# A pointwise pipeline over four chunks, small-tile convolutions, and part of a norm's statistics on ScalarE

## The diff under test

The pipeline now goes over 8 quads of four chunks. The first convolution writes four banks (0 to 3) in one go, from all four slices of 32 rows; the second writes its result into the same banks, as four 64 x 64 products for two chunks where a block-diagonal 128 x 128 matrix served before; the odd banks hold the two images of a pair in swapped halves in between. Of the four band banks of a chunk three still go to bn_stats; the fourth (bank 7) goes to ScalarE, which sums it and its square in two activations around a shift. The head merges the two kinds of statistics.

```diff
-    DUOS = PAIRS * CHUNKS // 2
-    UNITS = BANDS
+    ALLQ = PAIRS * QUADS
+    UNITS = BANDS // 2
...
+            def second_done(u):
+                p, k, j = u // CHUNKS, u % CHUNKS, u % QUAD
+                dve.wait_ge(pw2_done, u // 2 + 1)
+                nc.vector.scalar_tensor_tensor(... in0=bank[j] ...).then_inc(h2_ready, 1)
+            def band_statistics(u):
+                for e in range(UNITS):
+                    dve.wait_ge(band_done, u * UNITS + e + 1)
+                    for r in range(2 - e):
+                        nc.vector.bn_stats(b_stats[:, 2 * e + r, u, :], bank[4 + e * 2 + r][:, :])\
+                            .then_inc(band_seen, 1)
...
+            for v in range(ALLQ + 1):                       # VectorE
+                if v == 0:
+                    for n in range(QUAD):
+                        second_done(n)
+                    continue
+                for n in range(QUAD):
+                    u = (v - 1) * QUAD + n
+                    band_statistics(u)
+                    if n < 2 and v < ALLQ:
+                        second_done(v * QUAD + 2 * n)
+                        second_done(v * QUAD + 2 * n + 1)
...
+            def first(v):                                   # TensorE
+                if v >= 1:
+                    pe.wait_ge(h2_ready, v * QUAD)
                 for s in range(2):
-                    for jj in range(2):
-                        lo = (side * 2 + jj) * SUB
-                        for b in range(2):
-                            last = nc.tensor.matmul(bank[jj][b * C:(b + 1) * C, :], pw1s[lo:lo + SUB, ...], ...)
+                    for b in range(2):
+                        for j in range(QUAD):
+                            m = b ^ (j % 2)
+                            last = nc.tensor.matmul(bank[j][m * C:(m + 1) * C, :],
+                                                    pw1s[j * SUB:(j + 1) * SUB, 2 * p + b, s, :], ...)
-                    nc.tensor.matmul(bank[2 + n][:, :], pw2[:, :], mid[:, d % 2, n, :], ...)
+            def second(v, n):
+                pe.wait_ge(mid_ready, v * 2 + n + 1)
+                for r in range(2):
+                    for o in range(2):
+                        m = r ^ o
+                        last = nc.tensor.matmul(bank[2 * n + o][m * C:(m + 1) * C, :],
+                                                pw2[r * C:(r + 1) * C, r * C:(r + 1) * C],
+                                                mid[r * C:(r + 1) * C, 2 * n + o, :], start=True, stop=True)
+            def bands(u):
+                pe.wait_ge(h2_ready, u + 1)
+                for e in range(UNITS):
+                    if u >= 1:
+                        pe.wait_ge(band_seen, 3 * (u - 1) + 2 + e)
+                        if e == 1:
+                            pe.wait_ge(band_summed, u)
...
+            for v in range(ALLQ + 1):
+                if v < ALLQ:
+                    first(v)
+                for n in range(QUAD):
+                    if v >= 1:
+                        bands((v - 1) * QUAD + n)
+                    if v < ALLQ and n < 2:
+                        second(v, n)
...
+            def band_sums(u):                               # ScalarE
+                act.wait_ge(band_done, (u + 1) * UNITS)
+                nc.scalar.activation(bank[7][:, :], bank[7][:, :], ACT.Identity, bias=b_shift[:, 0:1],
+                                     accum_out=b_sums[:, 0, u:u + 1]).then_inc(sums_step, 1)
+                act.wait_ge(sums_step, u + 1)
+                nc.scalar.activation(bank[7][:, :], bank[7][:, :], ACT.Square,
+                                     accum_out=b_sums[:, 1, u:u + 1]).then_inc(band_summed, 1)
+            for v in range(ALLQ + 1):
+                for n in range(QUAD):
+                    if v < ALLQ and n < 2:
+                        mid_gelu(v, n)                      # two chunks
...
+                    if v >= 1:
+                        band_sums((v - 1) * QUAD + n)
... head:
-            for e in range(2):
-                last = nc.vector.bn_aggr(bmv[:, e, :], b_stats[:, e, :, :])
+            nc.vector.bn_aggr(bmv[:, 0, :], b_stats[:, 0:2, :, :].rearrange("p r u s -> p (r u) s"))
+            nc.vector.bn_aggr(bmv[:, 1, :], b_stats[:, 2, :, :])
+            ... one reduce_sum and nine operations on 128 x 1 or 128 x 2, most waiting for the one before
```

More of the change, by code:

```diff
@@ L110, in sweep_block_kernel @@
             taps = whole.enter_context(nc.sbuf_tensor("taps", [P, SWEEPS * SHIFTS, P], F32, side="right"))
[L111 to L114, removed]
+            b_stats = first.enter_context(nc.sbuf_tensor("b_stats", [P, 3, PAIRS * CHUNKS, BNF], F32, side="right"))
+            b_sums = first.enter_context(nc.sbuf_tensor("b_sums", [P, 2, PAIRS * CHUNKS], F32, side="right"))
+            b_shift = first.enter_context(nc.sbuf_tensor("b_shift", [P, 1], F32, side="right"))
+            middle(nc, sem, kern, z, z_stats, pw1q, parq, pw2, c2, b_stats, b_sums, b_shift,
+                   pcol, matrix, bank, taps)
+            head(nc, sem, x, x1s, z, c2, b_stats, b_sums, b_shift, pcol, matrix, bank, gn2_scale, gn2_bias)
         sweeps(nc, sem, x1s, out, taps, gn2_scale, gn2_bias, bank)
@@ L291, in _, with middle @@
                                          bias=zbias[:, q:q + 1]).then_inc(z_done, 1)
-def middle(nc, sem, kern, z, z_stats, pw1q, parq, pw2, c2, b_stats, pcol, matrix, bank, sweep_taps):
+def middle(nc, sem, kern, z, z_stats, pw1q, parq, pw2, c2, b_stats, b_sums, b_shift,
+           pcol, matrix, bank, sweep_taps):
     QUAD = 4
     QUADS = CHUNKS // QUAD
-    DUOS = PAIRS * CHUNKS // 2
-    UNITS = BANDS
+    ALLQ = PAIRS * QUADS
+    UNITS = BANDS // 2
     SUB = 32
@@ L315, in middle @@
         mean_w = sb("mean_w", [P, P])
-        mid = sb("mid", [P, 2, 2, CHUNK])
+        mid = sb("mid", [P, QUAD, CHUNK])
         mv = sb("bn1_mv", [P, 2])
@@ L326, in middle @@
         lshift = sb("ln_shift", [P, B, 2])
-        lbias = sb("ln_biasc", [P, PAIRS])
+        lbias = sb("ln_biasc", [P, PAIRS, 2])
         epst = sb("mid_eps", [P, 1])
@@ L361, in middle @@
         band_seen = sem("band_seen")
+        band_summed = sem("band_summed")
+        shift_ready = sem("shift_ready")
+        sums_step = sem("sums_step")
         def window(p, t, rows, r0, lo=0, hi=P):
@@ L448, in _ @@
             dve.wait_ge(ln_bias, 1)
-            nc.vector.tensor_scalar(lbias[:, :], bank[0][:, B:B + PAIRS], pcol(P_PW1B), None, ALU.add)\
-                .then_inc(ln_bias_ready, 1)
+            for o in range(2):
+                last = nc.vector.tensor_scalar(lbias[:, :, o], bank[2 * o][:, B:B + PAIRS], pcol(P_PW1B), None, ALU.add)
+            last.then_inc(ln_bias_ready, 1)
             for p in range(1, PAIRS):
@@ L456, in _ @@
                 last.then_inc(pw1s_ready, 1)
[L458 to L474, removed]
@@ L475, in _ @@
-            dve.wait_ge(band_seen, DUOS * UNITS * 2)
+            def second_done(u):
+                p, k, j = u // CHUNKS, u % CHUNKS, u % QUAD
+                dve.wait_ge(pw2_done, u // 2 + 1)
+                nc.vector.scalar_tensor_tensor(
+                    out=chunk(p, k).rearrange("p (i j) -> p i j", j=W2),
+                    in0=bank[j][:, :].rearrange("p (i j) -> p i j", j=W2),
+                    scalar=pcol(P_PW2B), in1=window(p, 4, ROWS2, k * ROWS2),
+                    op0=ALU.add, op1=ALU.add).then_inc(h2_ready, 1)
@@ new lines, in band_statistics @@
+            def band_statistics(u):
[4 more added lines that the diff above has]
+                            .then_inc(band_seen, 1)
+                if u == 0:
+                    dve.wait_ge(band_seen, 3)
+                    nc.vector.tensor_scalar(b_shift[:, :], b_stats[:, 2, 0, 1:2], -1.0, None, ALU.mult)\
+                        .then_inc(shift_ready, 1)
@@ new lines, in _ @@
+            for v in range(ALLQ + 1):
[9 more added lines that the diff above has]
+                        second_done(v * QUAD + 2 * n + 1)
+            dve.wait_ge(band_seen, ALLQ * QUAD * 3)
@@ L510, in _ @@
             pe.wait_ge(ln_ready, 1)
-            for b in range(2):
-                for s in range(2):
-                    last = nc.tensor.matmul(bank[0][b * C:(b + 1) * C, B:B + PAIRS], pw1q[0:SUB, s, :],
-                                            lshift[0:SUB, b:B:2, s], start=(s == 0), stop=(s == 1))
+            for o in range(2):
+                for b in range(2):
+                    m = b ^ o
+                    for s in range(2):
+                        last = nc.tensor.matmul(bank[2 * o][m * C:(m + 1) * C, B:B + PAIRS], pw1q[0:SUB, s, :],
+                                                lshift[0:SUB, b:B:2, s], start=(s == 0), stop=(s == 1))
             last.then_inc(ln_bias, 1)
@@ L517, in _ @@
             pe.wait_ge(o_ready, PAIRS * CHUNKS)
-            def first(d):
-                p, q, side = d // 4, d // 2 % 2, d % 2
-                if d % 4 == 0:
+            def first(v):
```

(67 more changed lines are left out.)

## The program it belongs to

```python
h = gelu(batchnorm(conv1x1(haar_dwt(gn(x)), w_c1)))   # 64 channels, 64 x 64
res = h
o = dwconv3x3(h, dw_w, dw_b)
o = layernorm_chw(o)
o = conv1x1(o, pw1_w, pw1_b)      # first pointwise convolution, 64 -> 64
o = gelu(o)
o = conv1x1(o, pw2_w, pw2_b)      # second pointwise convolution, 64 -> 64
h = o + res
h = gelu(batchnorm(conv1x1(h, w_c2, b_c2)))   # 64 -> 256: mean and variance over batch and pixels
x = x + haar_idwt(h)
# second block: four sweeps, each a chain of 127 line convolutions
```

## Baseline

| what | value |
|---|---|
| median of 3 runs | 3035.5 us (3033.86 to 3037.05) |
| profiled execution, its time | 3036.23 us |
| profiled execution, its span | 3034.4 us |
| PE busy | 2769.5 us (91%) |
| DVE busy | 1696.5 us (56%) |
| ACT busy | 633.2 us (21%) |
| first start of L529 (first pointwise) to last start of L552 (bands) | 262.9 to 412.2 us |
| L473 bn_stats of a band bank | x128, mean 685 ns |
| L464 bias and residual | x32, mean 750 ns |
| L596 gelu, 128 x 512 from a bank | x32, mean 684 ns |
| L738 head's gelu, bank to bank, 128 x 512 | x32, mean 750 ns |

### One profiled run, no edit

How to read it: one execution, slowest core, us unless ns; L and a number is a source line. 1 busy time by engine, 2 the same in 40 slices (tenths; PEclk the granted TensorE clock), 3 DMA queues, 4 the chain that set the end, 5 groups by cost and what they waited for, 6 DMA issues and landing times. The chain is left out here.

```text
span 3034.4 us, 63251 instructions
## 1 busy us (share of the span) xinstructions
PE 2769.5 (91%) x23794; PEld 2494.7 (82%) x23794; DVE 1696.5 (56%) x4907; ACT 633.2 (21%) x1429; POOL 314.0 (10%) x217
## 2 busy tenths in 40 slices
PE   5988975647999999999999996999999999999995
PEld 2454222217999999999999996999999999999995
DVE  6724777883444444466666664444444466666665
ACT  0142134546000555400000002300355500000000
POOL 0000037770000000000002220000000000002220
PEclk9998997878999999999999998999999999999998
DMA  6400029999900000000002998940000000000997
GB/s 263 194 20 2 1 78 268 258 255 266 93 0 0 0 0 0 0 0 0 0 0 28 123 111 172 189 42 0 0 0 0 0 0 0 0 0 0 103 126 102
DMA packets 898705, 204.39 MB, mean 67 GB/s; under 512 B 793568, under 2 KB 892000, under 8 KB 892384
## 3 DMA queue, kind: packets, MB, share of 16 engines
q1 hardware_dynamic: 898656, 203.73, 34.4%
HBM read 136.60 MB, written 67.11 MB: 67 GB/s over the span
## 5 line engine op out<-in xcount | busy, mean ns | idle before, releaser
L1030 PE MATMUL bank<-line,taps 128*128 128x128 f32 x20320 | 2273.5, 274 | 37.8 <-DVE line L1065 36.1
L1030 PEld LDWEIGHTS bank<-line,taps 128*128 128x128 f32 x20320 | 2272.7, 191 | 38.5 <-DVE line L1065 36.4
L1053 DVE SCALAR_TENSOR_TENSOR line<-bank,y 128x128 f32<-128x128 f32 x2032 | 675.7, 333 | 1060.4 <-PE bank L1030 1057.8
L1055 DVE SCALAR_TENSOR_TENSOR y<-bank,y 128x128 f32 (+1 forms) x1520 | 565.7, 372 | 0.0
L1010 ACT ACTIVATE y<-fresh 64x128 f32 (+1 forms) x1024 | 325.4, 318 | 708.8 <-DVE fresh L1055 702.8
L904 POOL TENSOR_TENSOR y<-y,res 128x1024 f32<-128x1024 f32 x48 | 113.7, 2413 | 2155.8 <-DVE y L1055 2050.7
L706 PE MATMUL bank<-z,c 128*128 128x512 f32 x256 | 149.5, 740 | 99.1 <-DVE x L832 96.3
L999 ACT ACTIVATE y<-y,gn_bias,gn_scale x128 | 93.7, 802 | 615.8 <-DMA y<-x_rows 613.6
L706 PEld LDWEIGHTS bank<-z,c 128*128 128x128 f32 x256 | 58.1, 239 | 189.7 <-DVE x L832 121.4
L1055 DVE SCALAR_TENSOR_TENSOR fresh<-bank,y 128x128 f32<-128x128 f32 x512 | 143.7, 281 | 0.0
L273 PE MATMUL bank<-xb,scaled 128*128 128x512 f32 x256 | 121.6, 636 | 0.0
(11 more groups left out here) (121 smaller groups left out, 574.2 us busy)
## 6 DMA issues: line engine op xcount, KB each, us to landing
xb<-in_x SPq DMA_DIRECT2D x16, 2048.0 KB, 17.0
xc<-in_x SPq DMA_DIRECT2D x32, 1024.0 KB, 9.9
x_rows<-x SPq DMA_DIRECT2D x64, 512.0 KB, 7.7
y<-x_rows SPq DMA_DIRECT2D x32, 1024.0 KB, 11.6
res<-x_rows SPq DMA_DIRECT2D x128, 256.0 KB, 6.4
out<-y SPq DMA_DIRECT2D x48, 512.0 KB, 10.9
out<-y SPq DMA_DIRECT2D x32, 160.0 KB, 3.9
out<-y SPq DMA_DIRECT2D x16, 128.0 KB, 2.7
```

The lines of the kernel that those rows point to most:

```text
L1030: last = nc.tensor.matmul(sums(c, sweep, parity), taps[:, sweep * SHIFTS + d, :], line[:, c, :, d:d + W2], start=(d == 0), stop=(d == SHIF ...
L1053: nc.vector.scalar_tensor_tensor(out=inner(line, c), in0=sums(c, sweep, parity), scalar=0.0, in1=src, op0=ALU.max, op1=ALU.add).then_inc(l ...
L1055: nc.vector.scalar_tensor_tensor(out=dst, in0=sums(c, sweep, parity), scalar=0.0, in1=src, op0=ALU.max, op1=ALU.add).then_inc(y_ready[c], 1)
```

## Forecast, written ahead of the run

The prediction took the pointwise pipeline's period as VectorE's work plus its wait for the second convolution. Eight quads save 33 us, fill and drain return about 4, small operations about 2: net 27, 3008.5 us, range 2997 to 3021.

## Timing with the edit

The edit saved 1.4% of the run time.

The changed kernel takes 2995.78 us, the median of 4 runs (2992.08 to 2996.05), against 3036.28 us (3033.86 to 3039.59, 4 runs): ratio 0.9863, 95% interval 0.9846 to 0.988. The predicted time was 3008.5 us.

The account below looks back on a forecast made before the run.

Parts of the forecast that it names:

- The step that failed: Head before the sweeps: only nine linked small operations near 0.2 us each added, less one shorter aggregation; no other change counted.
- No engine is full: Old pointwise pipeline, 8.58 us per two chunks: TensorE some 7 us of work, VectorE 6.7, ScalarE 1.27, each waiting in turn.
- the period is VectorE's work plus its waits: Old pipeline: period is VectorE's work plus its wait for the second convolution (1.55 + 0.32 us); new, about 13 us per four chunks.
- Eight quads save 8 x 4.1 = 33 us: Pointwise pipeline: four chunks fall from 17.2 to about 13 us, over eight quads 33 us saved.
- gives back about 4: Pointwise pipeline: filling and draining a pipeline of quads costs about 4 us of the saving.
- The added small operations give back about 2: Head's linked small operations, less one shorter aggregation, plus extra bias products: about 2 us of the saving lost.
- The way to a slower kernel: Pipeline: lighter stream leaves TensorE near 1.2 GHz, a quad some 21 us, time 3060 us; chance of slower 0.03.

## Afterwards

### Why the prediction missed

The prediction said 3008.5 us, with a range from 2997 to 3021; 2995.78 us lies 1.2 us below the range. The direction was right, and so was the length of a step of the new pipeline; the sum was short by 12.7 us. The step that failed is the one that left the head out: the prediction took its length as unchanged but for a few small operations, and 8 to 10 us came from there, through the place of its buffers in memory.

**The main cause of the gain.** Some 30 to 32 of the 40.5 us are the pipeline's. This comes from comparing the kernels with the head's large buffers at the same addresses, as those have an effect of their own (below). The old kernel with an unused small tile, which puts these buffers where the new kernel has them, took 3025.69 us, 29.9 more than the new kernel's 2995.78. The new kernel with its small tile twice as large, which puts them 32 bytes past a multiple of 64 as in the old kernel, took 3003.8 us, 31.6 less than the 3035.36 of the old kernel beside it. Packing TensorE's array and going over four chunks is most of that: the new kernel with all statistics given back to VectorE took 3001.62 us, 24.1 below the 3025.69 of the old pipeline with the same placement (the two were measured in different sets, in which the kernel before took 3036.17 and 3035.36 us). In the steady pipeline TensorE's busy time for four chunks fell from 15.9 to 11.7 us and the period from 17.2 to 12.8. One packed convolution was tried by itself: the second alone back on large tiles costs 11.5 us (3007.31 us). The first convolution's eight tiles and the longer step of four chunks were not separated by a run; what each is worth is not shown. The page on TensorEngine Tiling (Array Packing) of the Trainium skill, section Tiling Modes, has a 64 x 64 mode of four independent tiles; the trace agrees, with four such products for two chunks in 1.09 us where two of 128 x 128 took 1.98.

**"No engine is full", and the period is VectorE's work plus its waits.** The period of the new pipeline came out right, about 13 us for four chunks against 12.77 measured, with 10.1 us of VectorE's work and 1.94 + 0.72 of waits. The picture of the old pipeline was too even: the prediction gave TensorE some 7 us of work in a step of two chunks, while it was busy 7.95 of 8.58 us and so nearly full. The statistics moved to ScalarE pay only together with the packing. Given back to VectorE in the new pipeline they cost 1.34 us for four chunks and 6 to 7 us in all. Taken from VectorE in the old pipeline they left a step of two chunks at 8.52 us where it had 8.58, as VectorE only waited longer for the second convolution; that kernel took 3028.49 us, no less than the 3025.69 of the old one with the unused tile alone.

**"Eight quads save 8 x 4.1 = 33 us", and filling and draining "gives back about 4".** Four chunks save 17.16 - 12.77 = 4.39 us, so eight times that is 35.1. Between the profiles of before and after the whole pipeline became 34.9 us shorter, as if nothing were given back. But the granted clock rose from 0.50 to 1.00 some 7 us later in the profile of before than in that of after. The old pipeline was also seen with an early rise, in the kernel with the unused tile; there it took 144.7 us and not 149.3, and against that the new one saves 30.3 us, which gives back 4.8. So the term may have been right; whether the earlier rise is owed to the change is open, as the old pipeline showed both.

**"The added small operations give back about 2."** They gave back 1.4 us: 0.6 ahead of the first product, 0.8 between the last band product and the head's first.

**The step that failed: the head as unchanged.** It became shorter by 6.7 us in the profile. The merging of the statistics needs a tile of six numbers a partition, declared ahead of the head's large buffers, and this moves them by 32 bytes. The head, where VectorE waits for input pieces 14 times, is bound partly by its transfers. The tile alone, unused, brought the old kernel from 3035.36 to 3025.69 us and its head from 245.2 to 236.7 us; doubling the tile brought the new kernel back from 2995.78 to 3003.8 us and its head from 238.5 to 244.6 us. So 8 to 10 us of the 40.5 belong to where buffers start and neither to the pipeline nor to the convolutions; the head itself shows 6 to 8.5 of them. The larger figure may hold some of the clock's earlier rise, which the profile of the old kernel with the tile shows. With the buffers off a multiple of 64 again the time was 3003.8 us, inside the range and 4.7 below the forecast; of that rest 2.1 us is the larger saving of the eight steps and 0.6 the smaller operations.

**The way to a slower kernel**, TensorE staying near the lower clock level through a lighter stream, did not happen: the granted clock was 1.00 from 290 to 376 us, nearly the pipeline's end.

What stays open: which of the head's buffers make the difference, the input's, the output's or those of the gelu between them, which moved as well, and by what mechanism; moving one alone was not tried. The stretch between head and sweeps was 3.6 us shorter in the profile of after (34.2 against 37.8 us), but over all eight profiles it lies between 34.2 and 37.9 us in no order of placement: 37.9 with the tile in the old kernel, 36.5 with the larger tile in the new. It is put down to no cause.

### What to carry to other kernels

Where engines pass work round in a circle, cost a change by its place in the circle: 25% fewer statistics brought nothing while VectorE waited for TensorE, and 6 to 7 us once TensorE's products were packed. Before crediting a change with its whole gain, look at the stretches it should not touch, and if they moved, compare memory layouts: a new small tile can move every buffer behind it. A kernel whose transfers are on the path deserves a trial with its large buffers moved by 32 bytes, in both directions.

### What the runs showed of the hardware

- Buffers that transfers fill and empty, moved by 32 bytes: at 92544 and 129408 bytes the head took 236.5 to 239.5 us in six profiles, at 92512 and 129376, or 92576 and 129440, 245.2 and 244.6 us. The former are multiples of 64, the latter are not; three placements do not show that 64 is the step that counts. VectorE's own instructions on the input buffers did not change (681 ns each before and with the tile added), while its waits for input pieces went from 43.6 to 36.1 us, which points to the transfers. The page DMA: Bandwidth & Descriptors of the Trainium skill, section How a descriptor splits into AXI transactions, says of reads that a descriptor not starting at a multiple of 256 bytes also fetches the bytes from the boundary below, unused but paid for. None of the three placements is a multiple of 256; they lie 96, 128 and 160 bytes past one. By that rule the cost of reading the output buffers would grow from the first to the third; measured, the middle one is the fastest, and the measurement decides.
- Order of issue did not matter to packed products: sixteen 32 x 64 products took 1.97 us issued over eight tiles in turn, and 2.00 us issued as two halves of four tiles. Eight of them on four tiles took 1.95 us in the old pipeline.
- A ScalarE activation with an accumulating output is followed by an instruction of 0.19 us that reads the sum; in place in a bank the pair cost 0.66 + 0.19 us for the shift and 0.58 + 0.19 us for the square.
